# Attention and a gated feed-forward on one core: maxima over thirteen pairs, and the split of the projected Q and K a slot later

### Which function is being tuned?

```python
qkv = jnp.einsum('bsd,dhf->bshf', x, w_qkv) + b_qkv
q, k, v = jnp.split(qkv, 3, axis=-1)
q = q * cos + _rotate_half(q) * sin
k = k * cos + _rotate_half(k) * sin
...
scores = jnp.einsum('bhqd,bhkd->bhqk', q, k) / jnp.sqrt(jnp.float32(f))
scores = scores + alibi[None]
scores = jnp.where(causal == 0, -1000000000.0, scores)
weights = jax.nn.softmax(scores, axis=-1)
attn = jnp.einsum('bhqk,bhkd->bhqd', weights, v).transpose(0, 2, 1, 3)
return jnp.einsum('bshd,hdm->bsm', attn, w_out) + b_out
```

### Which lines change?

The maxima are spread over pairs 0 to 12, the eight projected halves over pairs 13 to 17. The rotary sums follow the halves. The high and low parts of a head's Q and K are made one slot later, in pairs 2 to 12, for the head that the slot before projected. In pairs 3 and 8 the low part of the second strip goes from GpSimd to VectorE.

```diff
-MAX_FROM, MAX_TO = 1, 13
+MAX_FROM, MAX_TO = 0, 13
 TURN_AT = MAX_TO
-PROJ_FROM = 13
+PROJ_AT = [13, 13, 14, 14, 15, 15, 16, 17]
 RING_AT = [[] for _ in range(NPAIR)]
 for _k, (_kind, _m) in enumerate(RING):
     RING_AT[MAX_FROM + _m * (MAX_TO - MAX_FROM) // NM if _kind == "max" else
-            TURN_AT if _kind == "turn" else PROJ_FROM + _m // 2].append(_k)
+            TURN_AT if _kind == "turn" else PROJ_AT[_m]].append(_k)
...
-HIGH_AT = [PROJ_FROM + b + 1 for b in range(NB)]
-LOW_AT = [min(PROJ_FROM + b + 2, NPAIR - 1) for b in range(NB)]
+SUM_AT = [PROJ_AT[2 * b + 1] for b in range(NB)]
+HIGH_AT = [NPAIR + p for p in (2, 5, 7, 11)]
+LOW_AT = [NPAIR + p for p in (3, 6, 8, 12)]
+
+
+def blocks_at(at, p, h, projecting, projected):
+
+    return ([(h.plus(2), b) for b in range(NB) if projected and at[b] == p + NPAIR] +
+            [(h.plus(3), b) for b in range(NB) if projecting and at[b] == p])
...
-LOW_BY = [int(j % 2 == 0 or 2 <= j // 2 < 14) for j in range(NS)]
+LOW_PAIRS = (0, 1, 3, 8, 14, 15, 16, 17)
+LOW_BY = [int(j % 2 == 0 or j // 2 not in LOW_PAIRS) for j in range(NS)]
...
-                    if projecting:
-                        for b in range(NB):
-                            if LOW_AT[b] == p:
-                                low_block(h.plus(3), b)
+                    for g, b in blocks_at(LOW_AT, p, h, projecting, attend and placing):
+                        low_block(g, b)
...
-                    if projecting:
-                        for b in range(NB):
-                            if HIGH_AT[b] == p:
-                                high(h.plus(3), b)
-                        if p == SPLIT_AT:
-                            weights_high(h.plus(3))
+                    for g, b in blocks_at(HIGH_AT, p, h, projecting, attend and placing):
+                        high(g, b)
+                    if projecting and p == SPLIT_AT:
+                        weights_high(h.plus(3))
...
-                    if projecting:
-                        if p == SPLIT_AT:
-                            projection_weights_low(h.plus(3))
-                        if 0 <= p - PROJ_FROM < NB:
-                            sum_block(h.plus(3), p - PROJ_FROM)
+                    if projecting and p == SPLIT_AT:
+                        projection_weights_low(h.plus(3))
+                    for g, b in blocks_at(SUM_AT, p, h, projecting, attend and placing):
+                        sum_block(g, b)
```

### What does the profiler show before the change?

The page is one execution under the profiler, slowest core; times in us unless marked ns, Lnnn a source line. Parts: engine busy times, 40 slices in busy tenths (PEclk is TensorE's granted clock), DMA queues, the critical chain, the costliest instruction groups (busy, mean ns, idle before and its releaser), DMA issues. The chain is left out here.

```text
span 1236.4 us, 26674 instructions
## 1 busy us (share of the span) xinstructions
PE 1086.2 (88%) x10564; PEld 865.1 (70%) x10564; DVE 868.4 (70%) x1528; ACT 775.6 (63%) x964; POOL 694.7 (56%) x576
## 2 busy tenths in 40 slices
PE   1466689999999999999999999999998597999997
PEld 1244368787777877878777787777786475777775
DVE  5554667778767788777887878768671365788786
ACT  1233046667665776757777767667778375778775
POOL 0011048788776887878878888778888920000000
PEclk9888569899888999989999999899999798999998
DMA  6042760725617074370642724607352455030200
GB/s 233 0 153 102 143 126 2 143 46 101 130 15 144 4 142 88 58 144 12 135 96 50 144 51 95 135 11 140 79 131 86 154 173 102 1 77 22 57 10 9
DMA packets 125919, 109.51 MB, mean 89 GB/s; under 512 B 103097, under 2 KB 107714, under 8 KB 118882
## 3 DMA queue, kind: packets, MB, share of 16 engines
q1 hardware_dynamic: 125794, 107.80, 38.8%
HBM read 38.38 MB, written 18.94 MB: 46 GB/s over the span
## 5 line engine op out<-in xcount | busy, mean ns | idle before, releaser
L375 POOL TENSOR_TENSOR prob_lo<-prob,prob_hi 128x512 f16<-128x512 f32 (+1 forms) x480 | 553.1, 1173 | 108.3 <-ACT prob L752 103.5
L523 DVE TENSOR_REDUCE mxp<-psB 128x1 f32<-128x512 f32 (+3 forms) x640 | 348.6, 603 | 118.9 <-PE psB L946 63.9
L751 ACT ACTIVATE prob_hi<-psA 128x1024 f16<-128x1024 f32 (+1 forms) x288 | 280.7, 975 | 162.9 <-PE psA L972 98.6
L752 ACT ACTIVATE prob<-psA 128x1024 f32<-128x1024 f32 (+1 forms) x288 | 279.9, 972 | 0.0
L969 PE MATMUL psA<-Qx,Kx 69*128 69x512 f32 (+3 forms) x640 | 246.8, 390 | 24.9 <-ACT prob L752 24.8
L999 PE MATMUL psB<-v,prob_hi 128*128 128x65 f16 x2176 | 239.2, 196 | 14.9 <-issue 13.7
L999 PEld LDWEIGHTS psB<-v,prob_hi 128*128 128x128 f16 x2176 | 205.0, 98 | 61.9 <-issue 51.0
L1001 PE MATMUL psB<-v,prob_hi 128*128 128x64 f16 x2176 | 238.2, 198 | 0.0
L1003 PE MATMUL psB<-v,prob_lo 128*128 128x65 f16 x2176 | 236.9, 194 | 0.0
L972 PE MATMUL psA<-Ql,Kl 128*128 128x512 f32 (+3 forms) x640 | 235.0, 377 | 0.0
L941 PE MATMUL psB<-Kx,Qx 68*128 68x512 f32 (+3 forms) x640 | 215.1, 438 | 14.7 <-DMA Qx<-qk_parts 14.7
(11 more groups left out here) (179 smaller groups left out, 1541.0 us busy)
## 6 DMA issues: line engine op xcount, KB each, us to landing
Kl<-qk_parts SPq DMA_DIRECT2D x32, 512.0 KB, 9.8
Ql<-qk_parts SPq DMA_DIRECT2D x32, 512.0 KB, 9.7
Kx<-qk_parts SPq DMA_DIRECT2D x16, 512.0 KB
Qx<-qk_parts SPq DMA_DIRECT2D x16, 512.0 KB
v<-v_scratch SPq DMA_DIRECT2D x32, 256.0 KB, 5.8
att_scratch<-att SPq DMA_DIRECT2D x16, 512.0 KB, 7.5
v_scratch<-prob_hi SPq DMA_DIRECT2D x16, 256.0 KB, 2.1
v_scratch<-prob_lo SPq DMA_DIRECT2D x16, 256.0 KB, 2.3
```

Of the source, the lines that this page charges most:

```text
L375: engine.tensor_tensor(strip(prob_lo, h, j), prob[:, j % 4, c0:c1], strip(prob_hi, h, j), ALU.subtract).then_inc(s_pl[LOW_BY[j]], 1)
L523: red = dve.tensor_reduce(mxp[:, qt, k0 // TB:k0 // TB + 1], ring(k)[:, col:col + w], AX.X, ALU.max)
L751: act.activation(prob_hi[:, 2 * n:2 * n + 2, :].rearrange("p a b -> p (a b)")[:, c0:c1], scores, ACT.Exp)
L752: act.activation(prob[:, 2 * (p % 2):2 * (p % 2) + 2, :].rearrange("p a b -> p (a b)")[:, c0:c1], scores, ACT.Exp).then_inc(s_exp, 1)
```

### How fast was the old version?

| | |
|---|---|
| time, median of 2 runs | 1245.35 us (1241.82 to 1248.88) |
| profiled execution, own time | 1238.19 us |
| its span | 1236.4 us |
| PE busy | 1086.2 us (88%) |
| DVE busy | 868.4 us (70%) |
| ACT busy | 775.6 us (63%) |
| POOL busy | 694.7 us (56%) |
| mean granted clock of PE, share of full speed | 0.934 |

### What was expected?

The prediction took TensorE to bound the kernel, nearly always busy except at passages between heads. 35 us of empty time less 12 for VectorE and 5 not filled gave 18 us saved: 1227 us, range 1210 to 1246.

### Faster or slower?

Change in run time: -5.1%.

The kernel takes 1176.94 us (median of 11 executions, 1173.72 to 1181.83) where the kernel before, measured beside it, takes 1240.85 us (10 executions, 1234.89 to 1248.88): a ratio of 0.9488, 95% interval 0.9458 to 0.9518. The profiled execution has a span of 1177.6 us, before 1236.4.

The account below looks back on a forecast made before the run.

Parts of the forecast that it names:

- at most 15 x 2.35 = 35 us can go: At 15 passages between heads, TensorE stands empty 2.35 us each; filling this saves at most 35 us.
- 12 us of VectorE's price: In the pairs that find maxima, TensorE sometimes waits for VectorE's added work: 0.8 us a head, 12 us.
- The fit on average: VectorE's 7.1 us of added work per head fits its 6.2 us idle plus about 2.4 us of room.
- 5 us of empty time not filled: At the passage some 5 us stay empty, since ScalarE's exponentials still need 2 us a pair.
- ScalarE's exponentials and casts: In the last and first pair ScalarE owes two exponentials per pair and casts, and the scores wait for it.
- The first pair's maxima: Maxima put into the first pair, with a projection half in the last, give TensorE work at the passage.
- would fit barely: Transfers of the next head's Kx and Qx land near 592 us, first pair starts near 593; no term.
- The slower way: In maxima pairs TensorE waits 4 us a head for VectorE, regains 2.2: about 1272 us; slower by over 2%: 0.09.

### Why the gain was over three times the forecast

**The main cause.** Casts and low parts of Q and K (ScalarE rounds the projected Q and K to a high part, VectorE makes the low part that is left) stood at the passage from one head to the next, in the queues of ScalarE and VectorE, ahead of what TensorE waited for there. Moved to the middle pairs of the next head, with nothing else changed, they gave 1171.8 us, ratio 0.944 [0.936, 0.952], as much as the whole change (1176.9 us, 0.949 [0.946, 0.952]); the slot, one head's share of the loop, went from 49.58 us to 47.31 on average, and none of thirteen had a fall of TensorE's clock any more. Of the 58.8 us between the profiled spans of the kernel before and of the whole change, 33 are the shorter slot (13 x 2.5 us), 26 the falls of the clock that the empty passage had brought in five of thirteen slots, minus 4.3 a new wait for transfers, and 4 what lies outside these slots. The forecast was 18 us: 35 us of empty time, less 12 for VectorE and 5 not filled.

**The step that failed: "at most 15 x 2.35 = 35 us can go".** The 2.35 us of empty TensorE per passage were read rightly, and the slot at full clock became 2.5 us shorter. But the ceiling was set by the hole's own length. In five of thirteen slots before, TensorE's clock fell to 0.50 (1.2 GHz) right after the hole, for about 10 us of full work (once about 17), and the slot took 54.2 us or more in place of 49.58. So the ceiling left out 26 us in thirteen slots. Filling the hole with products of no use, with all else as before, left the slot at 49.58 us, took every fall out of the thirteen slots and brought the kernel to 1208.5 us, ratio 0.974 [0.965, 0.982]: that is the clock's part by itself. The page before showed it, with an 8 in the row of the granted clock every few slices of the heads; the passage chosen for the prediction was one without a fall. The Trainium skill, TensorE: Matmul & The Clock Gate, Part 1, names these two clocks and says that activity releases the throttle; the trace agrees, at 1.00 and 0.50.

**The 12 us of VectorE's price did not come.** The forecast was that low parts among the maxima would make TensorE wait 0.8 us a head for a free bank. In its list of waits no product of TensorE waits for a reduction; VectorE's idle time before the wide reductions shrank from 86.6 to 17.3 us instead. Only TensorE's weight loads waited for reductions a little longer (14.3 us in all, before 12.0), and its products covered that: a slot without another wait is busy for 47.06 of 47.06 us. The fit on average, which the forecast had worked out, was the right answer; the three PSUM banks that TensorE can fill ahead of VectorE were enough. The terms were also smaller in sum: a low part of Q and K takes 0.98 us in its new place, 1.34 us in the old (0.68 to 1.78 for one form there), and a strip of the weights 0.88 us where 0.85 was reckoned. The Trainium skill, GPSIMD Engine Reference, Specifications, says that GpSimd shares its SBUF interfaces with VectorE and contends with its instructions of two SBUF inputs; these have two. The trace of the run that moved the maxima and projections alone agrees: there low parts took 0.68 us where GpSimd stood idle and 1.63 to 1.78 us where it worked beside them. But in the kernel after some took 0.67 us beside a busy GpSimd, so that is not all of it, and the rest was not found.

**The 5 us of empty time not filled did not come either.** In the passages without a wait TensorE is busy throughout (2.00 of 2.00 us), and in thirteen slots no wait of its products for ScalarE is listed.

**What held the passage was half misread.** The forecast named ScalarE's exponentials and casts. They made 1.13 us at the passage looked at; the other 1.05 us, which the profile puts down to "issue" and so to no releaser, were the division of the old head's last block, queued on VectorE behind low parts. With the low parts alone moved, that half went (48.26 us a slot), ScalarE's half stayed (1.06 us), and no clock fell: 1191.1 us.

**The first pair's maxima were counted among what fills the hole.** The forecast named two remedies, more work for TensorE in the last and first pair (the maxima and projections moved, here the ring's shift) and the casts taken away. The second did it, together with the low parts. With the ring's shift alone, and the casts and low parts left near the passage, the kernel took 1276.2 us, ratio 1.029 [1.019, 1.040]; with the ring's shift alone undone, it took 1175.9 us beside 1176.1 us for the whole. Moved into the first pair, the maxima wait for the transfers of Kx and Qx (the next head's operands), which the forecast had said would fit barely and left out: 6.9 us in eight waits. Over thirteen slots the whole change takes about as long with the shift (615.9 us) as without it (617.5).

**The slower way** (VectorE cannot keep up, 1272 us) did not occur in this change. A near relative of it did in the ring's shift alone, where VectorE's queue holds reductions, a strip, a low part and a division in a row, and TensorE waits up to 1.92 us for that division, 24.9 us in 13 waits.

**What stays open.** The medians differ by 63.9 us, the profiled spans by 58.8. The kernel before varies with its mean granted clock: executions of 1230.6, 1238.2 and 1249.3 us had 0.941, 0.934 and 0.924. So slower ones most likely held more falls (18.7 us would be four of 4.65, an estimate), but only the one of 1238.2 us has a trace. Why five passages of thirteen brought a fall, and not all, was not found.

### What carries over to other kernels?

Price a hole in TensorE's work by what follows it as well: look at the granted clock behind every recurring hole, and count the slots that are longer at a lower clock, before setting a ceiling. Find who holds a hole by asking of each engine's queue what stands ahead of the instruction that is waited for; a releaser called "issue" can be a division behind another engine's backlog. Take the work that can wait out of that queue first; giving TensorE more to do in the hole can make it worse.

### What did the runs show of the hardware that was not expected?

- A passage with 2.35 us of empty TensorE in two pieces of about 1.1 us was followed by a clock of 0.50 in five of thirteen slots, four at some 4.65 us each (54.2 against 49.58) and one at 7.4 us; with 1.06 us empty none of thirteen was.
- Eight products of 512 columns that nothing reads, in every slot but the last, made the kernel 2.6% faster (1208.5 us).
- One form of subtraction on VectorE, 128 x 512, took between 0.68 and 1.78 us within one kernel. In the run with the ring's shift alone it took 0.68 us where GpSimd was idle and 1.63 to 1.78 us beside a working GpSimd.
